# Graph network, first edge pass and softmax: dot products by one reduction, edge-value stores issued by SyncE, softmax on 112 lanes

## What was changed

Each of the two dot products was two additions of 128 elements per lane (x+y, then +z) and becomes one `tensor_reduce` over the three components; the order of VectorE's work at the head of the body changes with it. The store of a group's edge values moves from ScalarE's queue (three groups behind its work) to SyncE's, eight groups behind the loads that SyncE issues; the waits for the last stores and the load of the target windows now follow one another on SyncE. In `softmax` a row holds 14 tiles (1,792 edges) instead of 16, so 112 lanes are used instead of 98, and a change of target is marked by a scaled difference of neighbouring targets (one pass) instead of a comparison and a multiplication (two passes).

```diff
-SEG_TILES = 16
+SEG_TILES = 14
...
-        FIRST, SECOND, THIRD = 14, 9, 2
-        MSG, VY, TURNED, DOT2, DOT3, CROSS3, DONE_S = 4, 5, 6, 7, 8, 10, 12
-        MIXED, SUMMED, GV, VY_2, TURNED_2, DOT2_2 = 1, 2, 3, 4, 5, 6
+        FIRST, SECOND, THIRD = 13, 8, 2
+        MSG, VY, TURNED, DOT, CROSS3, DONE_S = 4, 5, 6, 7, 9, 11
+        MIXED, SUMMED, GV, VY_2, TURNED_2 = 1, 2, 3, 4, 5
...
+        BEHIND = 2 * RING
...
-        def rounds(engine, body):
-
-            for r in range(RING):
-                body(r, r, 0)
+        def rounds(engine, body, first=1):
+
+            for i in range(first):
+                for r in range(RING):
+                    body(i * RING + r, r, i)
             last = groups // RING - 1
-            if last > 1:
-                with engine.Fori(1, last) as i:
+            if last > first:
...
+                store(u - BEHIND, r % 2)
+
+            def store(v, slot):
+                if not present(v):
+                    return
+                sp.wait_ge(third, (v + 1) * THIRD)
+                sp.dma_start(h_d[v], h_rows[:, slot].rearrange("p t k -> p (t k)")).then_inc(stored[slot], 16)
+
+            rounds(sp, load, BEHIND // RING)
+            for v in range(groups - BEHIND, groups):
+                store(v, v % 2)
+            for slot in range(2):
+                sp.wait_ge(stored[slot], 16 * (groups // 2))
             sp.dma_start(dst_i[:], dst_windows).then_inc(windows_in, 16)
...
-                store(u - 3, 1 - slot)
...
-            def store(v, slot):
-                if not present(v):
-                    return
-                act.wait_ge(third, (v + 1) * THIRD)
-                act.dma_start(h_d[v], h_rows[:, slot].rearrange("p t k -> p (t k)")).then_inc(stored[slot], 16)
...
-            store(groups - 3, (groups - 3) % 2)
             keep(groups - 1, RING - 1, (groups - 1) % 2, 0)
-            store(groups - 2, groups % 2)
-            store(groups - 1, (groups - 1) % 2)
-            for slot in range(2):
-                act.wait_ge(stored[slot], 16 * (groups // 2))
...
-            def dot_of_two(u):
+            def dot(u):
                 dve.wait_ge(first, u * FIRST + VY)
-                add(dsum[:], vy[:, :, 0, :], vy[:, :, 1, :]).then_inc(first, 1)
-
-            def dot_of_three(u):
-                dve.wait_ge(first, u * FIRST + DOT2)
-                add(dsum[:], dsum[:], vy[:, :, 2, :]).then_inc(first, 1)
+                nc.vector.tensor_reduce(dsum[:], vy[:].rearrange("p t x c -> p t c x"), AX, ALU.add).then_inc(first, 1)
...
-            def second_dot_of_two(w):
-                if present(w):
-                    dve.wait_ge(second, w * SECOND + VY_2)
-                    add(dsum2[:], vy2[:, :, 0, :], vy2[:, :, 1, :]).then_inc(second, 1)
...
-            def second_dot_of_three(w):
+            def second_dot(w):
                 if present(w):
-                    dve.wait_ge(second, w * SECOND + DOT2_2)
-                    add(m2[:, :, 6 * CV:7 * CV], dsum2[:], vy2[:, :, 2, :]).then_inc(second, 1)
+                    nc.vector.tensor_reduce(m2[:, :, 6 * CV:7 * CV], vy2[:].rearrange("p t x c -> p t c x"), AX,
+                                            ALU.add).then_inc(second, 1)
...
-                second_dot_of_two(w)
+                second_cross_of_two(w)
                 message_of_tile(r, 1)
-                second_cross_of_two(w)
+                second_dot(w)
                 message_of_tile(r, 2)
-                second_dot_of_three(w)
+                second_cross_of_third(w)
                 message_of_tile(r, 3)
-                second_cross_of_third(w)
                 products_with_y(u)
-                dot_of_two(u)
+                dot(u)
                 heads_with_y(x, rx)
-                dot_of_three(u)
                 cross_of_two(u)
...
+        WIDTHS = [min(4, SEG_TILES - c) for c in range(0, SEG_TILES, 4)]
+        C4 = len(WIDTHS)
...
-                then(nc.vector.tensor_tensor(breaks[side][:], dst[:, 1:edges_on + 1],
-                                             dst[:, 2 * side:2 * side + edges_on], ALU.not_equal))
-                then(nc.vector.tensor_scalar(breaks[side][:], breaks[side][:], -FAR, None, ALU.mult))
+                then(nc.vector.tensor_tensor(breaks[side][:], dst[:, side:side + edges_on],
+                                             dst[:, side + 1:side + 1 + edges_on], ALU.subtract))
...
-                k = d.up(nc.vector.tensor_scalar(breaks[side][:], dst[:, 1:edges_on + 1], dst[:, outer:outer + 1], -FAR,
-                                                 ALU.not_equal, ALU.mult))
+                k = d.up(nc.vector.tensor_scalar(breaks[side][:], dst[:, 1:edges_on + 1], dst[:, outer:outer + 1],
+                                                 1.0 if side else -1.0, ALU.subtract, ALU.mult))
...
-            then(nc.vector.tensor_copy(dst[:], dst_i[:]))
+            then(nc.vector.tensor_scalar(dst[:], dst_i[:], FAR / nodes, None, ALU.mult))
```

More of the change, by code:

```diff
@@ L58 @@
 FAR = 1.0e38
+OUTSIDE = -2.2e38
 F32 = mybir.dt.float32
@@ L599, in edges @@
         vy2 = sb("vy2", [P, T, 3, CV])
-        dsum2 = sb("dsum2", [P, T, CV])
         d12 = sb("d12", [P, T, 2, 3, CV])
@@ L658, in turn @@
             return k + 1 if isinstance(u, int) and u == 0 else u * 6 + (k - 1)
-        def rounds(engine, body):
-            for r in range(RING):
-                body(r, r, 0)
+        def rounds(engine, body, first=1):
+            for i in range(first):
+                for r in range(RING):
+                    body(i * RING + r, r, i)
             last = groups // RING - 1
-            if last > 1:
-                with engine.Fori(1, last) as i:
+            if last > first:
+                with engine.Fori(first, last) as i:
                     for r in range(RING):
@@ L722, in load @@
                 load_basis(sp, rbf[:, r, :], rbf_d, at, rbf_in[r])
-            rounds(sp, load)
+                store(u - BEHIND, r % 2)
[9 more added lines that the diff above has]
+                sp.wait_ge(stored[slot], 16 * (groups // 2))
             sp.dma_start(dst_i[:], dst_windows).then_inc(windows_in, 16)
@@ L1039, in scalars_by_weights @@
                 mult(both_s, bc(msg[:, :, 0:CS], 2, 2), of_s).then_inc(first, 1)
-                dve.wait_ge(first, u * FIRST + DOT3)
+                dve.wait_ge(first, u * FIRST + DOT)
                 mult(m1[:, :, CS:MID], dsum[:], radial_w[:, :, W_VV0:W_VV0 + CV]).then_inc(first, 1)
@@ L1154, in _ @@
             gated_with_y(v)
-            second_dot_of_two(v)
             second_cross_of_two(v)
-            second_dot_of_three(v)
+            second_dot(v)
             second_cross_of_third(v)
@@ L1164, in _, with softmax @@
             dve.wait_ge(third, groups * THIRD)
-def softmax(nc, dst_i, windows_in, logits, ident, sums):
+def softmax(nc, dst_i, windows_in, logits, ident, sums, nodes):
     tiles = logits.shape[1]
@@ L1199, in softmax @@
         block = ctx.enter_context(nc.Block())
-        C4 = SEG_TILES // 4
-        AHEAD_SCANNED, BEFORE_MARKED, BEFORE_CARRIED = 3 + HEADS, 6 + HEADS, 12 + HEADS
-        AFTER_MARKED, AFTER_CARRIED = 15 + 2 * HEADS, 19 + 2 * HEADS
+        WIDTHS = [min(4, SEG_TILES - c) for c in range(0, SEG_TILES, 4)]
+        C4 = len(WIDTHS)
+        AHEAD_SCANNED, BEFORE_MARKED, BEFORE_CARRIED = 2 + HEADS, 5 + HEADS, 10 + HEADS
+        AFTER_MARKED, AFTER_CARRIED = 13 + 2 * HEADS, 17 + 2 * HEADS
         CENTRED = [AFTER_CARRIED + n for n in (4, 6, 9, 12)]
@@ L1206, in _ @@
         def _(pool):
-            pool.wait_ge(own, 3)
+            pool.wait_ge(own, 2)
             nc.gpsimd.memset(sums[:], 0.0).then_inc(cleared, 1)
@@ L1216, in _ @@
                     pe.wait_ge(taken, n - IN + 1)
-                for j in range(4):
+                for j in range(WIDTHS[c4]):
                     last = nc.tensor.transpose(ps_in[n % IN][0:parts, j * P:(j + 1) * P],
@@ L1245, in _ @@
                 act.wait_ge(turned, n + 1)
-                nc.scalar.activation(rows[:, hd, c4 * 512:(c4 + 1) * 512], ps_in[n % IN][0:parts, :],
+                size = WIDTHS[c4] * P
+                nc.scalar.activation(rows[:, hd, c4 * 512:c4 * 512 + size], ps_in[n % IN][0:parts, 0:size],
                                      ACT.Copy).then_inc(taken, 1)
@@ L1250, in _ @@
                 act.wait_ge(back, n + 1)
-                nc.scalar.activation(by_tile[:, c4 * 4:c4 * 4 + 4, :, hd],
-                                     ps_out[n % 2][:].rearrange("p (c q) -> p c q", c=4)[:, :, 0:parts],
+                nc.scalar.activation(by_tile[:, c4 * 4:c4 * 4 + WIDTHS[c4], :, hd],
+                                     ps_out[n % 2][:].rearrange("p (c q) -> p c q", c=4)[:, 0:WIDTHS[c4], 0:parts],
                                      ACT.Exp).then_inc(expd, 1)
@@ L1272, in scan @@
                     out, step, fed = best[:, hd, ::-1], breaks[1][:, ::-1], best[:, hd, ::-1]
```

(8 more changed lines are left out.)

## What the kernel has to compute

```python
msg_s = (s_n @ Ws_src)[src] + (s_n @ Ws_dst)[dst]
msg_v = einsum('ncx,cd->ndx', v_n, Wv_src)[src] + einsum('ncx,cd->ndx', v_n, Wv_dst)[dst]
y0, y1 = rsh[:, 0], rsh[:, 1:4]
w1 = rbf @ W_rbf
m1_s, m1_v = _cg_tp(msg_s, msg_v, y0, y1, w1 ...)   # has einsum('eci,ei->ec', v, y1) and cross(v, y1)
a = sum(leaky(m1_s @ W_alpha) * alpha_dot)
ex = exp(a - segment_max(a, dst)[dst])
alpha = ex / (segment_sum(ex, dst)[dst] + 1e-16)
val_s, val_v = ...                                   # gated values of m1
m2_s, m2_v = _cg_tp(val_s, val_v, y0, y1, w2 ...)    # the same products again
h = concat(m2_s @ Ws_vlin, m2_v by Wv_vlin)
out = node + projection of segment_sum(alpha * h, dst)
```

## Baseline

| what | value |
|---|---|
| time, median of 3 runs (lowest to highest) | 7298.54 us (7295.36 to 7298.69) |
| profiled execution, its own time / its span | 7298.65 us / 7296.9 us |
| first edge pass, steady part 250 to 4250 us | VectorE busy 3919.11, TensorE 3605.41, GpSimd 3011.28, ScalarE 2973.51 us of 4000 |
| end of the pass to first softmax work on VectorE | 4234.39 to 4237.02 us |
| softmax on VectorE | 4237.02 to 4313.03 us |
| whole span, busy: VectorE / TensorE / ScalarE / GpSimd | 92% / 90% / 71% / 69% |
| granted TensorE clock, whole span | 0.977 |

### Profiler output for the unedited kernel

One profiled execution on the slowest core, in us unless ns is written; L12 is line 12 of the kernel. 1 busy time (PEld: TensorE's weight loads), 2 busy tenths in 40 slices (PEclk: granted clock), 3 DMA queues, 4 the chain that ended last, 5 costly groups with the idle time before them and its releaser, 6 DMA issues. The chain is left out here.

```text
span 7296.9 us, 193665 instructions
## 1 busy us (share of the span) xinstructions
PE 6542.8 (90%) x43972; PEld 5183.6 (71%) x43973; DVE 6727.0 (92%) x16742; ACT 5210.5 (71%) x16950; POOL 5055.8 (69%) x5222
## 2 busy tenths in 40 slices
PE   5799999999899989899998959998799999999997
PEld 3588888888888888888888859985455555555556
DVE  8799999999999999999999988878799999999996
ACT  6577777777777777777777721117788888888885
POOL 0677777777777777777777739860777777777760
PEclk8899999999999999999999979999899999999999
DMA  8544444444444444444444438766555555555556
GB/s 270 120 109 110 112 110 109 110 109 109 108 108 111 109 108 108 109 109 109 109 109 109 112 101 249 222 173 128 126 142 142 141 141 142 142 141 141 142 136 206
DMA packets 971815, 967.56 MB, mean 133 GB/s; under 512 B 452750, under 2 KB 788750, under 8 KB 971662
## 3 DMA queue, kind: packets, MB, share of 16 engines
q0 software_dynamic: 225792, 385.65, 23.2%
q1 hardware_dynamic: 512032, 346.40, 17.7%
q10 hardware_dynamic: 233936, 234.90, 9.7%
HBM read 677.57 MB, written 288.65 MB: 132 GB/s over the span
## 5 line engine op out<-in xcount | busy, mean ns | idle before, releaser
L742 POOL DMA_INDIRECT e_g_src<-table_src,e_idx x1568 | 1527.0, 974 | 477.6 <-issue 477.6
L742 POOL DMA_INDIRECT e_g_dst<-table_dst,e_idx x1568 | 1503.6, 959 | 477.7 <-issue 415.2
L2013 POOL DMA_INDIRECT f_e<-table,f_src x1568 | 1489.6, 950 | 465.6 <-issue 430.0
L781 PE MATMUL e_ps_t<-ident,e_m 128*128 128x128 f32 (+1 forms) x7840 | 1148.9, 277 | 381.4 <-DVE e_m L1001 381.0
L2072 PE MATMUL f_ps_a<-sums 128*128 128x384 f32 x3936 | 1403.3, 500 | 1.5 <-DVE sums L2172 1.5
L781 PEld LDWEIGHTS e_ps_t<-ident,e_m 128*128 128x128 f32 (+1 forms) x7840 | 870.2, 140 | 503.1 <-issue 465.1
L2072 PEld LDWEIGHTS f_ps_a<-sums 128*128 128x128 f32 x3936 | 708.2, 190 | 505.2 <-issue 97.5
L874 ACT ACTIVATE e_m1t<-e_ps_t 128x512 f32<-128x512 f32 (+1 forms) x1176 | 692.1, 596 | 310.9 <-PE e_ps_t L781 190.6
L807 PE MATMUL e_ps_v<-e_w_v,e_m1t 128*128 128x64 f32 x3136 | 649.4, 289 | 0.0
L838 PE MATMUL e_ps_h<-e_w_h,e_m2t 96*128 96x96 f32 x3136 | 648.6, 289 | 0.0
L837 PEld LDWEIGHTS e_ps_h<-e_w_h,e_m2t 128*128 128x128 f32 x3136 | 507.0, 191 | 190.4 <-issue 188.9
(11 more groups left out here) (268 smaller groups left out, 16173.5 us busy)
## 6 DMA issues: line engine op xcount, KB each, us to landing
edge_values<-e_h ACTq DMA_DIRECT2D x392, 330.0 KB
r_h<-edge_values SPq DMA_DIRECT2D x196, 660.0 KB, 4.1
sums<-sums ACTq DMA_DIRECT2D x492, 192.0 KB
e_g_src<-table_src,e_idx POOLq DMA_INDIRECT x1568
e_g_dst<-table_dst,e_idx POOLq DMA_INDIRECT x1568
f_e<-table,f_src POOLq DMA_INDIRECT x1568
f_rbf<-basis SPq DMA_DIRECT2D x492, 48.0 KB
basis<-t_part SPq DMA_DIRECT2D x42, 448.0 KB, 3.1
```

The source lines that it names most:

```text
L742: pool.indirect_dma_start(out=into[:, r, t, :], out_offset=None, in_=table, in_offset=bass.IndirectOffsetOnAxis(ap=idx[:, r, c:c + 1], axi ...
L781: last = nc.tensor.transpose(ps_t[bank][0:channels, t * P:(t + 1) * P], rows(t), ident[:])
L2013: pool.indirect_dma_start(out=rows_of_units[:, (place * RING + r) * T + t, :], out_offset=None, in_=table, in_offset=bass.IndirectOffsetOn ...
```

## Timing with the edit

Run time stayed within half a per cent, up by 0.44%.

| | median us | range | runs |
|---|---|---|---|
| before | 7298.21 | 7295.04 to 7299.74 | 8 |
| changed | 7330.82 | 7326.55 to 7332.99 | 8 |

The ratio is 1.0044, 95% interval 1.0033 to 1.0055: slower by 32.6 us. The profiled execution took 7332.18 us (span 7330.4 us; granted TensorE clock 0.977, as before).

The account below looks back on a forecast made before the run. The prediction took VectorE, at about 10.25 us a group in the first edge pass, to replace GpSimd (10.13 us) as the bound: 7298.5 + 50 for the pass - 7 around the softmax = 7342 us, range 7305 to 7372.

Parts of the forecast that it names:

- GpSimd sets the pace and VectorE is nearly tied with it; GpSimd is almost never held up: First edge pass: GpSimd's eight indirect transfers need about 10.1 us a group, almost never held up; VectorE needs near 10.0 us.
- Two reductions cost 0.13 us a group more than four additions: VectorE, first edge pass: each reduction put at 0.47 us against 0.40 us for two additions; two add 0.13 us a group.
- The last message addition now stands right before its reader, +0.11 us: VectorE, first edge pass: without the cross product between, the reader starts 0.03 us after the addition's end, not 0.08 before.
- VectorE needs 10.25 us and the pass loses about 50 us: First edge pass: VectorE becomes the bound at about 10.25 us; 0.12 to 0.13 us over 392 groups, about +50 us.
- Moving ScalarE's stores buys nothing: First edge pass: ScalarE's store issue was off the path that sets the time, so moving it gains nothing.
- The softmax gains and the exposed load of the windows give back part, -7 us: Softmax: scans an eighth shorter, two savings of 1.2 us; window load after last stores exposes some 4 us; together about -7.

## Review

### Why the prediction was right, and where its sum was off

The forecast was 7342 us, slower by 44 us; 7330.8 us was measured, slower by 32.6 us.

The main cause of the loss: the dot products as reductions, with the order of VectorE's work that came with them, made VectorE the engine that sets the pace of the first edge pass. The pass went from 10.135 to 10.278 us a group, +56 us. With the dot products alone changed the pass took the same 10.278 us a group and the kernel was slower by 0.49% (0.32 to 0.66); with them alone put back it took 10.108 us a group and the kernel was faster than before by 0.46%. The order had the larger part: with the reductions kept and one independent operation moved back between the last message addition and its reader, the pass took 10.173 us a group. The new order without the reductions was not run.

Point by point:

- *GpSimd sets the pace and VectorE is nearly tied with it; GpSimd is almost never held up.* The tie is right, the last part is not. An undisturbed transfer took 946 ns and the next began 305 ns later, 10.01 us for eight; the pace of 10.135 us came with transfers that took longer, some 0.13 us a group in all, which the idle time does not show. VectorE waited 46 us for gathered rows before, and 0.1 us is left. An undisturbed VectorE group was 9.92 us long against a measured pace of 10.135 us. With the update of the logits, which adds 0.16 us to every fourth group, its own need was 9.96 us where the forecast had 10.0.
- *Two reductions cost 0.13 us a group more than four additions.* Right in kind, too small: a reduction of 384 elements keeps the engine for 0.50 to 0.51 us, not the 0.47 us of an elementwise operation of that size, since it takes 0.585 us instead of 0.55 us. The additions took 0.40 us a pair, so the difference is 0.2 us a group. This is the term that was mis-sized. The Trainium skill (page "VectorE: DVE Perf Modes", section "The perf-mode tier table") gives `tensor_reduce` and fp32 `tensor_tensor` the same one-element tier; the trace agrees up to the 0.03 us.
- *The last message addition now stands right before its reader, +0.11 us.* Right. The two start 0.35 us apart, where with an independent operation behind the addition it is 0.24 us. With one operation moved back between them the kernel took 7287.7 us, 43 us less, and the pass 10.173 us a group. That is more than the whole change lost: the reductions had used up VectorE's slack behind GpSimd, so nearly all of the stall's 0.11 us reached the pace.
- *VectorE needs 10.25 us and the pass loses about 50 us.* An undisturbed group grew by 0.33 us (9.92 to 10.25), and 0.14 us of it reached the pace: the slack behind GpSimd took the rest. The pass lost 56 us against the forecast 50. The forecast started from a need 0.04 us too high and added 0.07 us too little for the reductions, so its 10.25 us were in part two errors that cancel.
- *Moving ScalarE's stores buys nothing.* Right for the changed kernel, where the pass is as long as without the move, 10.278 us a group. Wrong in general: with the move alone the kernel was faster by 0.31% (0.18 to 0.43), as GpSimd's transfers came out shorter (968 and 950 ns instead of 973 and 959) while GpSimd set the pace. A gain on the pacemaker of before was lost as the reductions made another engine the pacemaker.
- *The softmax gains and the exposed load of the windows give back part, -7 us.* Measured -5.5 us: -10.5 us in the softmax, +5.0 us from the last product to its start, since SyncE loads the windows only after the last store has landed.
- *What the forecast had no term for:* the second edge pass, whose code the change does not touch, became 19.3 us shorter. This is why the total came out below the forecast although the first pass lost more; without it the kernel would have taken about 7350 us, which also lies in the forecast range. VectorE's compiled program has 38 instructions less in the changed kernel. Eight kernels fall in two groups: with 1,663 or 1,665 VectorE instructions the pass took 1979.9 to 1984.8 us, with 1,627 or 1,629 it took 1965.6 to 1967.2 us. The changed kernel with 38 tiny fills ahead of the pass, and so 1,665 instructions, took 1980.1 us there; the remaining 4 us or so are unexplained. What changes is the step where the loop turns, once in four steps: 4.34 us before, 4.17 us changed, 4.31 us padded. The Trainium skill (page "Runtime: NRT & Kernel Launch", section "Instruction fetch mechanics") says that instructions are fetched in blocks of 256 and that a taken branch out of the blocks at hand waits for a fetch. No such wait shows here: the changed kernel's trace lists 55 loads of instructions, and in none of the eight traces does one fall between 5460 and 7090 us, while this loop turned. That the place acts is shown; how it acts is open.

### What to carry to other kernels

Before replacing operations on an engine that is close to the pacemaker, add up starts, not durations: small independent VectorE operations overlap, so two of 128 elements (0.40 us) are cheaper than one reduction of 384 (0.50 us), and fewer instructions were more time. Keep one independent operation between a result and its reader; the exchange of two lines was worth 43 us here. And cut the two traces into stages before crediting a total to a change: here a later loop gained 19 us, 15 of them by where its code came to lie.

### What the runs showed of the hardware that was not expected

- The turn of a loop cost about 0.4 us or 0.24 us on top of a 3.93 us step, depending on how many instructions lay ahead of it in VectorE's program, and with no load of instructions while the loop ran; over 123 rounds the difference is about 20 us.
- `tensor_reduce` over an inner dimension of 3 (384 elements in, 128 out) took 585 ns; an elementwise operation that writes 384 took 545 to 555 ns.
- GpSimd's indirect transfers took 5 and 9 ns less on average (968 and 950 instead of 973 and 959 ns) when the stores moved from ScalarE's queue to SyncE's. Why was not settled.
- When VectorE set the pace, GpSimd showed no more idle time than before (0.30 us between two transfers); its transfers grew instead, the last of eight from 949 to 1138 ns, and ended 0.08 to 0.10 us after one particular VectorE addition in 379 groups of 379. So the idle time of GpSimd does not tell here whether it is held up; the length of its transfers does.
